# Cutting GpSimd's affine pass in four pieces an image instead of two, in a group-normalised binary 3x3 convolution

## The chip, the cores and the metric

The kernel runs on one core of a Trainium2 chip. The metric is the device time of one launch in microseconds (us). The kernel before took 517.06 us as the median of three runs (516.23 to 517.08). Engine names follow the profile: PE is TensorE, PEld its weight load, DVE is VectorE, ACT is ScalarE, POOL is GpSimd, SP is SyncE, which issues the loads and stores.

## The reference

The input is 64 images of 128 channels by 56 x 56 pixels in float32. Each is group-normalised (32 groups of 4 channels), and the layer is then a pre-activation binary convolution with a residual, added to the input once more:

```
g   = group_norm(x)                      # 32 groups, eps 1e-5
y   = conv3x3(sign(g), scale * sign(w))  # scale: mean |w| of an output channel
y   = batch_norm_inference(y)            # gamma, beta, mean, var of a channel
out = x + y + g
```

Since g is (x - m) * r with the mean m and the reciprocal deviation r of the group, x + g and batch norm's shift together are one affine function of x for each channel: x * (1 + r) + (shift - m * r). Only the convolution's sums then remain to be added, each multiplied by one factor of its output channel.

## The kernel before

The images go in 32 pairs (`n`). The two images of a pair (`h` = 0 and 1) lie side by side in one of six buffers `xt`; the result is formed in place there and stored from there.

For every pair, ScalarE takes the signs of both images (`s`, line 326). VectorE packs the two sign images into one number per pixel, 3072 times the second plus the first, in two halves of 28 rows: `pack(n, 0)` and `pack(n, 1)`, line 484, `pk`. TensorE convolves the packed image (line 384, seven chunks of eight rows, nine taps each, into `conv`), so one convolution serves two images. ScalarE reads the second image's sums out of `conv` (line 336, `bot`), TensorE subtracts them again (line 393), and VectorE adds both to the output: `finish_first` (line 492, reads `conv` and `xt`) and `finish_second` (line 500, reads `bot` and `xt`), each for a group of four chunks (1792 pixels) and a group of three (1344 pixels).

The statistics of the next pairs run beside this: ScalarE sums the first image and its squares (lines 314 and 319), VectorE does the second image with seven bn_stats and an aggregation (lines 462 and 468), GpSimd spreads them over the groups (`spread`, line 281), a small matmul sums them (line 371), and VectorE aggregates them (line 477).

GpSimd works out the affine function's two numbers per channel in five tiny instructions (lines 256 to 263, 128 x 2 elements each) and then applies it in place to both images: `scale(n, 0)` and `scale(n, 1)`, line 273, `tensor_scalar` with multiply and add. Each image is cut in `JP` pieces of `JN` pixels. Each piece raises the semaphore `scaled`. `finish_first` of a pair waits until the first image's pieces are done, `finish_second` until all of the pair's are. Before its last piece of a pair, GpSimd waits until VectorE has done the first packing of the next pair (`packed`, line 271).

There is no scheduler: each engine executes its own queue in the order in which the code writes it. VectorE's order in the round of pair n is: group aggregation (n+1), bn_stats and aggregation (n+2), finish of the last three chunks of pair n-1 (first, then second image), `pack(n+1, 0)`, finish of the first four chunks of pair n (first, then second image), `pack(n+1, 1)`. GpSimd's order is: the five tiny instructions (n), the pieces of image 0, the pieces of image 1, `spread` (n+2).

Of the kernel before, what the change touches and what calls it, by code (L numbers as in the profile page):

```python
# [20 lines left out]
def gn_binary_conv_kernel(nc: bass.Bass, x: bass.AP, weight: bass.AP, gamma: bass.AP, beta: bass.AP,  # L21
# [30 lines left out]
    DPIECES = HW // PIECE  # L52
    TUP = 2 * DPIECES

    JP = 2
    JN = HW // JP
    WP = W + 2
    TURNS = 4
    assert CHUNKS == 7 and CHUNK <= 512 and DPIECES * PIECE == HW and JP * JN == HW

# [5 lines left out]
    def there(n):  # L66
        return 0 <= n < P

    def groups(n):
        return GRL if n == P - 1 else GR  # L70
# [4 lines left out]
    with ExitStack() as ctx:  # L75
# [147 lines left out]
        @block.gpsimd  # L223
        def _(pool):
            count = [0]

            def chain(ins):
                count[0] += 1
                ins.then_inc(pool_step, 1)
                pool.wait_ge(pool_step, count[0])  # L230

            chain(pool.memset(ident[:, :], 0.0))
            pool.affine_select(out=ident[:, :], in_=ident[:, :], compare_op=ALU.not_equal, fill=1.0, base=0,
                               pattern=[[-1, C]], channel_multiplier=1).then_inc(ident_ready, 1)

            chain(pool.memset(same[:, :, :], 1.0))
            chain(pool.affine_select(out=same[:, :, :], in_=same[:, :, :], compare_op=ALU.is_ge, fill=0.0, base=0,
                                     pattern=[[-CG, GROUPS], [0, CG]], channel_multiplier=1))
            pool.affine_select(out=same[:, :, :], in_=same[:, :, :], compare_op=ALU.is_ge, fill=0.0, base=CG - 1,
                               pattern=[[CG, GROUPS], [0, CG]], channel_multiplier=-1).then_inc(same_ready, 1)  # L240
            chain(pool.memset(halfneg[:, :], -0.5))
            chain(pool.memset(gneps[:, :], GN_EPS))
            chain(pool.memset(one[:, :], 1.0))
            def normalization():
                pool.wait_ge(bn_loaded, 64)
                chain(pool.tensor_scalar(bnvare[:, :], bn[:, 3:4], BN_EPS, None, ALU.add))
                chain(pool.tensor_tensor(bnr[:, :], bnvare[:, :], halfneg[:, 0:1], ALU.pow))
                chain(pool.tensor_tensor(inv[:, :], bnr[:, :], bn[:, 0:1], ALU.mult))
                chain(pool.tensor_tensor(minv[:, :], inv[:, :], bn[:, 2:3], ALU.mult))
                chain(pool.tensor_tensor(obias[:, 0:1], bn[:, 1:2], minv[:, :], ALU.subtract))  # L250
                pool.tensor_tensor(obias[:, 1:2], bn[:, 1:2], minv[:, :], ALU.subtract).then_inc(bn_ready, 1)
                pool.wait_ge(bn_ready, 1)

            def parameters(n):
                pool.wait_ge(group_ready, 2 * (n + 1))
                pool.tensor_tensor(vare[:, :], group[n % 2][:, :, 1], gneps[:, :], ALU.add).then_inc(vare_ready, 1)  # L256
                pool.wait_ge(vare_ready, n + 1)
                pool.tensor_tensor(rstd[:, :], vare[:, :], halfneg[:, :], ALU.pow).then_inc(rstd_ready, 1)  # L258
                pool.wait_ge(rstd_ready, n + 1)
                pool.tensor_tensor(mr[:, :], group[n % 2][:, :, 0], rstd[:, :], ALU.mult).then_inc(mr_ready, 1)  # L260
                pool.tensor_tensor(xscale[:, :], rstd[:, :], one[:, :], ALU.add).then_inc(affine_ready, 1)
                pool.wait_ge(mr_ready, n + 1)
                pool.tensor_tensor(xbias[:, :], obias[:, :], mr[:, :], ALU.subtract).then_inc(affine_ready, 1)
                pool.wait_ge(affine_ready, 2 * (n + 1))

            def scale(n, h):
                pool.wait_ge(signed, 2 * n + h + 1)
                for q in range(JP):
                    if h == 1 and q == JP - 1 and there(n + 1):

                        pool.wait_ge(packed, PKN * (n + 1) + 1)
                    part = xt[n % NB][:, h, q * JN:(q + 1) * JN]
                    pool.tensor_scalar(part, part, xscale[:, h:h + 1], xbias[:, h:h + 1], ALU.mult, ALU.add)\  # L273
                        .then_inc(scaled, 1)

            def spread_out(n):
                if n >= 1:
                    pool.wait_ge(summed, n)
                pool.wait_ge(act_square, n + 1)
                pool.wait_ge(chan_ready, n + 1)  # L280
                pool.tensor_tensor(spread[:, :, :, :], chan[n % 2][:, :, :].unsqueeze(2).to_broadcast([C, 2, CG, 3]),  # L281
                                   place[:, :].unsqueeze(1).unsqueeze(3).to_broadcast([C, 2, CG, 3]), ALU.mult)\
                    .then_inc(spread_ready, 1)

            pool.wait_ge(place_ready, 1)
            spread_out(0)
            normalization()
            spread_out(1)
            for n in range(P):
                parameters(n)  # L290
                scale(n, 0)
                scale(n, 1)
                if there(n + 2):
                    spread_out(n + 2)
# [127 lines left out]
        def _(dve):  # L422
# [64 lines left out]
            def finish_first(n, g):  # L487
                lo, hi = groups(n)[g]
                dve.wait_ge(scaled, 2 * JP * n + JP)
                dve.wait_ge(top_ready, G * n + g + 1)  # L490
# [4 lines left out]
            def finish_second(n, g):  # L495
                lo, hi = groups(n)[g][0] * CHUNK, groups(n)[g][1] * CHUNK
                dve.wait_ge(scaled, 2 * JP * (n + 1))
                dve.wait_ge(bot_ready, G * n + g + 1)
# [57 lines left out]
```

## Time and profile before

| | |
|---|---|
| median of three runs | 517.06 us |
| profiled execution | 516.31 us, of which the profile's span is 514.6 us |
| PE busy | 480.8 us (93% of the span) |
| DVE busy | 479.9 us (93%) |
| ACT busy | 462.6 us (90%) |
| POOL busy | 357.9 us (70%) |
| bytes moved | 206.54 MB, mean 401 GB/s; the load and store queue fills 95.3% of the DMA engines' time |
| TensorE's granted clock | 0.999 of full speed |

Three engines and the DMA engines are each busy for more than nine tenths of the time; GpSimd is the least busy. Busy time counts an instruction from its start to its end, so an instruction that has started and is held up counts as busy. In the lists below a row gives the start and the duration of an instruction, or of several merged ones with their count (x3); in square brackets stands the idle time ahead of it and what ended it.

### The profile page before, as it was taken

The page shows a single profiled execution, that of the slowest core. Times are in us where ns is not written, and L with a number is a line of the kernel's source. Part 1 is how long each engine was busy: PE and PEld are TensorE (multiplying, and loading weights), DVE is VectorE, ACT ScalarE, POOL GpSimd, SP SyncE. Part 2 cuts the span into 40 slices and gives each one's busy share as a digit, 9 for nine tenths or more (in the row PEclk, how much of TensorE's full clock was granted, in tenths as well). Part 3 has the DMA queues.
Part 4 walks back from the last instruction along what each step waited for, and adds up shares of the span by engine and source line. Part 5 has one row for each costly group of instructions (what it writes and reads, how often), then busy time and mean ns, then how long its engine had stood idle before and what let it go on. Part 6 is the DMA issues. An engine that isn't in the chain of part 4 may idle for free.

```text
span 514.6 us, 6639 instructions
## 1 busy us (share of the span) xinstructions
PE 480.8 (93%) x2313; PEld 405.6 (79%) x2313; DVE 479.9 (93%) x537; ACT 462.6 (90%) x262; POOL 357.9 (70%) x338
## 2 busy tenths in 40 slices
PE   0079999999999999999999999999999999999995
PEld 0078888888888888888888888888878888887884
DVE  1668999999999999999999999999999999999876
ACT  4899999999999999999999999999899898989721
POOL 1157767678767677887767778776767876666882
PEclk9999999999999999999999999999999999999999
DMA  8999895999999999999999999999999999996678
GB/s 293 427 427 397 321 426 225 391 404 430 428 428 427 432 428 422 429 426 430 426 430 426 428 426 432 427 431 425 426 420 432 428 427 428 430 427 283 251 325 332
DMA packets 20336, 206.54 MB, mean 401 GB/s; under 512 B 2768, under 2 KB 3024, under 8 KB 4432
## 3 DMA queue, kind: packets, MB, share of 16 engines
q1 hardware_dynamic: 19728, 206.12, 95.3%
q8 instruction: 19, 0.31, 0.2%
q10 hardware_dynamic: 576, 0.00, 0.1%
q14 instruction: 13, 0.11, 0.1%
HBM read 103.35 MB, written 102.76 MB: 401 GB/s over the span
## 4 chain that ended last, share of the span: by engine, by line
DVE 57%; DMA 24%; PE 10%; issue 6%; ACT 2%; DVEq 1%; SPq 1%; ACTq 0%
DVE tuples L462 16%; DVE xt L500 15%; DMA out_dram<-xt 15%; DVE pk L484 13%; DVE xt L492 11%; DMA xt<-in_x_dram 9%; PE conv L384 9%; DVE group L477 1%; ACT s L326 1%; PE conv L393 1%; ACT junk L314 1%; SPq L174 0%; DVEq L75 0%; SPq L179 0%; DVE chan L468 0%
## 5 line engine op out<-in xcount | busy, mean ns | idle before, releaser
L384 PE MATMUL conv<-pk,wT 128*128 128x448 f32 x2016 | 455.6, 380 | 11.0 <-DVE pk L484 9.1
L384 PEld LDWEIGHTS conv<-pk,wT 128*128 128x128 f32 x2016 | 378.0, 189 | 59.9 <-issue 13.0
L273 POOL TENSOR_SCALAR xt<-xt,xscale,xbias 128x1568 f32<-128x1568 f32 x128 | 213.5, 1682 | 112.4 <-DVE pk L484 109.1
L326 ACT ACTIVATE s<-xt,group 128x3136 fp8e4<-128x3136 f32 x64 | 182.8, 2904 | 5.8 <-DVE group L477 4.1
L462 DVE BATCH_NORM_STATS2 tuples<-xt 128x6 f32<-128x448 f32 x224 | 119.8, 605 | 7.6 <-DMA xt<-in_x_dram 7.6
L500 DVE SCALAR_TENSOR_TENSOR xt<-bot,oscale,xt 128x1792 f32<-128x1792 f16 (+1 forms) x66 | 123.0, 1863 | 0.7 <-POOL xt L273 0.5
L492 DVE SCALAR_TENSOR_TENSOR xt<-conv,oscale,xt 128x1792 f32<-128x1792 f32 (+1 forms) x66 | 116.7, 1768 | 6.3 <-PE conv L393 6.2
L336 ACT ACTIVATE bot<-conv 128x1792 f16<-128x1792 f32 (+1 forms) x66 | 94.3, 1428 | 24.4 <-PE conv L384 24.4
L484 DVE SCALAR_TENSOR_TENSOR pk<-s 128x1568 fp32r<-128x1568 fp8e4 x64 | 114.1, 1784 | 2.1 <-ACT s L326 2.1
L314 ACT ACTIVATE junk<-xt 128x3136 fp8e4<-128x3136 f32 x32 | 90.2, 2819 | 10.9 <-DMA xt<-in_x_dram 8.5
L319 ACT ACTIVATE junk<-xt,chan 128x3136 fp8e4<-128x3136 f32 x32 | 92.9, 2904 | 0.0
L258 POOL TENSOR_TENSOR rstd<-vare,halfneg 128x2 f32<-128x2 f32 x32 | 68.5, 2139 | 2.5
L393 PE MATMUL conv<-bot,negb 128*128 128x448 f16 x224 | 53.8, 355 | 0.2 <-ACT bot L336 0.2
L393 PEld LDWEIGHTS conv<-bot,negb 128*128 128x128 f16 x224 | 16.6, 98 | 24.8 <-ACT bot L336 8.2
L256 POOL TENSOR_TENSOR vare<-group,gneps 128x2 f32<-128x2 f32 x32 | 33.4, 1043 | 0.2 <-issue 0.2
L281 POOL TENSOR_TENSOR spread<-chan,place 128x24 f32<-128x24 f32 x32 | 7.5, 235 | 27.3 <-DVE chan L468 15.1
L260 POOL TENSOR_TENSOR mr<-group,rstd 128x2 f32<-128x2 f32 x32 | 22.0, 687 | 2.5
L371 PEld LDWEIGHTS small<-spread,same 128*128 128x128 f32 x64 | 12.6, 198 | 11.0 <-issue 9.6
L371 PE MATMUL small<-spread,same 128*128 128x24 f32 x64 | 10.0, 235 | 9.4 <-POOL spread L281 9.4
L477 DVE BATCH_NORM_AGGREGATE group<-small 128x2 f32<-128x12 f32 x64 | 9.3, 186 | 5.4 <-PE small L371 4.1
L468 DVE BATCH_NORM_AGGREGATE chan<-tuples 128x2 f32<-128x42 f32 x32 | 11.0, 345 | 1.1
L362 PE MATMUL conv<-ident,xt 128*128 128x128 bf16 x9 | 1.1, 309 | 8.2 <-ACT xt L303 8.2
(38 smaller groups left out, 38.3 us busy)
## 6 DMA issues: line engine op xcount, KB each, us to landing
xt<-in_x_dram SPq DMA_DIRECT2D x64, 1568.0 KB, 15.0
out_dram<-xt SPq DMA_DIRECT2D x60, 1568.0 KB, 15.0
out_dram<-xt SPq DMA_DIRECT2D x6, 448.0 KB, 2.6
out_dram<-xt SPq DMA_DIRECT2D x2, 896.0 KB, 4.3
out_dram<-xt SPq DMA_DIRECT2D x2, 672.0 KB, 3.2
xt<-in_L_conv_weight_dram SPq DMA_DIRECT2D x1, 576.0 KB, 4.7
out_dram<-xt SPq DMA_DIRECT2D x2, 224.0 KB, 2.5
bn<-in_L_conv_gamma_dram ACTq DMA_DIRECT2D x1, 0.5 KB, 4.9
```

Of the source, the lines that this page charges most:

```text
L258: pool.tensor_tensor(rstd[:, :], vare[:, :], halfneg[:, :], ALU.pow).then_inc(rstd_ready, 1)
L273: pool.tensor_scalar(part, part, xscale[:, h:h + 1], xbias[:, h:h + 1], ALU.mult, ALU.add)\
L314: act.activation(junk[:, :], xt[b][:, 0, :], ACT.Copy, saturate=False, scale=1.0 / HW, accum_out=chan[n % 2][:, 0, 1:2]).then_inc(act_mean, 1)
L319: act.activation(junk[:, :], xt[n % NB][:, 0, :], ACT.Square, saturate=False, scale=-1.0, bias=chan[n % 2][:, 0, 1:2], accum_out=chan[n % ...
L326: act.activation(s[:, h, :, :].rearrange("c h w -> c (h w)"), xt[n % NB][:, h, :], ACT.Sign, saturate=False, scale=-1.0, bias=group[n % 2] ...
L336: act.activation(bot[:, lo * CHUNK:hi * CHUNK].rearrange("o (q m) -> o q m", q=hi - lo), conv[:, lo:hi, 0:CHUNK], ACT.Copy, scale=TICK / ( ...
L384: last = pe.matmul(conv[:, c, 0:CHUNK], wT[:, t, :], pk[n % 2][:, c * ROWS + ky:(c + 1) * ROWS + ky, kx:kx + W], start=(t == 0), stop=(t = ...
L393: last = pe.matmul(conv[:, c, 0:CHUNK], negb[:, :], bot[:, c * CHUNK:(c + 1) * CHUNK], start=False, stop=True, skip_group_check=True)
L462: last = dve.bn_stats(tuples[n % 2][:, 2 * i:2 * i + 2, :].rearrange("c k j -> c (k j)"), xt[b][:, 1, i * PIECE:(i + 1) * PIECE])
L484: dve.scalar_tensor_tensor(out=pk[n % 2][:, 1 + lo:1 + hi, 1:1 + W], in0=s[:, 1, lo:hi, :], scalar=B, in1=s[:, 0, lo:hi, :], op0=ALU.mult, ...
L492: dve.scalar_tensor_tensor(out=part, in0=conv[:, lo:hi, 0:CHUNK], scalar=oscale[0][:, 0:1], in1=part, op0=ALU.mult, op1=ALU.add).then_inc( ...
L500: dve.scalar_tensor_tensor(out=part, in0=bot[:, lo:hi], scalar=oscale[1][:, 0:1], in1=part, op0=ALU.mult, op1=ALU.add).then_inc(bot_done, 1)
```

## The change

`JP`, the number of pieces of an image, goes from 2 to 4, and `JN`, the pixels of a piece, from 1568 to 784. The wait for the next pair's first packing, which stood ahead of the last piece of the second image (`JP - 1`), now stands ahead of its third piece (`JP // 2`). The counts that VectorE waits for on `scaled` are written with `JP` and follow. The names and the order of the other engines' instructions are as before.

```diff
-    JP = 2
+    JP = 4
     JN = HW // JP
...
             def scale(n, h):
                 pool.wait_ge(signed, 2 * n + h + 1)
                 for q in range(JP):
-                    if h == 1 and q == JP - 1 and there(n + 1):
+                    if h == 1 and q == JP // 2 and there(n + 1):
 
                         pool.wait_ge(packed, PKN * (n + 1) + 1)
                     part = xt[n % NB][:, h, q * JN:(q + 1) * JN]
```

GpSimd's queue for one pair before, from the first piece to the first tiny instruction of the next pair (`xt` is the pair's buffer, `vare` the first tiny result, and in brackets stand the semaphores waited for):

```order
L273 TENSOR_SCALAR xt<-xt,xscale,xbias 128x1568 [waits signed,affine_ready]
L273 TENSOR_SCALAR xt<-xt,xscale,xbias 128x1568
L273 TENSOR_SCALAR xt<-xt,xscale,xbias 128x1568 [waits signed]
L273 TENSOR_SCALAR xt<-xt,xscale,xbias 128x1568 [waits packed]
L281 TENSOR_TENSOR spread<-chan,place 128x24 [waits chan_ready,act_square,summed]
L256 TENSOR_TENSOR vare<-group,gneps 128x2 [waits group_ready]
```

The same stretch of GpSimd's queue after the change:

```order
L273 TENSOR_SCALAR xt<-xt,xscale,xbias 128x784 [waits signed,affine_ready]
L273 TENSOR_SCALAR xt<-xt,xscale,xbias 128x784 x3
L273 TENSOR_SCALAR xt<-xt,xscale,xbias 128x784 [waits signed]
L273 TENSOR_SCALAR xt<-xt,xscale,xbias 128x784
L273 TENSOR_SCALAR xt<-xt,xscale,xbias 128x784 [waits packed]
L273 TENSOR_SCALAR xt<-xt,xscale,xbias 128x784
L281 TENSOR_TENSOR spread<-chan,place 128x24 [waits chan_ready,act_square,summed]
L256 TENSOR_TENSOR vare<-group,gneps 128x2 [waits group_ready]
```

Four instructions have become eight. The wait for `packed` stands ahead of the same pixel as before, the middle of the second image: one piece of 1568 followed it, now two pieces of 784 do. Three pieces stood ahead of it, now six.

## Rows read from the trace of the kernel before

**Rows 1.** The page's busy time, and its chain of work that ended last.

```profile
PE 480.8 (93%) x2313; PEld 405.6 (79%) x2313; DVE 479.9 (93%) x537; ACT 462.6 (90%) x262; POOL 357.9 (70%) x338
...
DVE 57%; DMA 24%; PE 10%; issue 6%; ACT 2%; DVEq 1%; SPq 1%; ACTq 0%
```

**Rows 2.** Timeline of VectorE, one round (start us, us, engine, line, operation).

```profile
236.77 2.08 DVE L500 SCALAR_TENSOR_TENSOR xt<-bot,oscale,xt 128x1792 f32<-128x1792 f16 x1
238.76 1.78 DVE L484 SCALAR_TENSOR_TENSOR pk<-s 128x1568 fp32r<-128x1568 fp8e4 x1
...
246.31 1.83 DVE L500 SCALAR_TENSOR_TENSOR xt<-bot,oscale,xt 128x1344 f32<-128x1344 f16 x1
248.06 1.78 DVE L484 SCALAR_TENSOR_TENSOR pk<-s 128x1568 fp32r<-128x1568 fp8e4 x1
249.77 2.07 DVE L492 SCALAR_TENSOR_TENSOR xt<-conv,oscale,xt 128x1792 f32<-128x1792 f32 x1
251.76 2.08 DVE L500 SCALAR_TENSOR_TENSOR xt<-bot,oscale,xt 128x1792 f32<-128x1792 f16 x1
253.76 1.78 DVE L484 SCALAR_TENSOR_TENSOR pk<-s 128x1568 fp32r<-128x1568 fp8e4 x1
```

**Rows 3.** Timeline of GpSimd over the same round.

```profile
236.89 2.01 POOL L256 TENSOR_TENSOR vare<-group,gneps 128x2 f32<-128x2 f32 x1
...
241.32 0.20 POOL L261 TENSOR_TENSOR xscale<-rstd,one 128x2 f32<-128x2 f32 x1
241.47 0.20 POOL L263 TENSOR_TENSOR xbias<-obias,mr 128x2 f32<-128x2 f32 x1
241.78 4.96 POOL L273 TENSOR_SCALAR xt<-xt,xscale,xbias 128x1568 f32<-128x1568 f32 x3
249.94 1.68 POOL L273 TENSOR_SCALAR xt<-xt,xscale,xbias 128x1568 f32<-128x1568 f32 x1 [3.21 <-DVE pk L484]
...
251.77 0.20 POOL L256 TENSOR_TENSOR vare<-group,gneps 128x2 f32<-128x2 f32 x1
```

**Rows 4.** Timeline of GpSimd, then of VectorE, over the next round.

```profile
256.00 4.97 POOL L273 TENSOR_SCALAR xt<-xt,xscale,xbias 128x1568 f32<-128x1568 f32 x3
...
261.19 1.61 DVE L500 SCALAR_TENSOR_TENSOR xt<-bot,oscale,xt 128x1344 f32<-128x1344 f16 x1
```

**Rows 5.** Timeline of GpSimd, then of VectorE, in the last pair.

```profile
501.33 2.98 POOL L273 TENSOR_SCALAR xt<-xt,xscale,xbias 128x1568 f32<-128x1568 f32 x1
...
500.05 2.72 DVE L500 SCALAR_TENSOR_TENSOR xt<-bot,oscale,xt 128x1344 f32<-128x1344 f16 x1
...
504.35 1.15 DVE L500 SCALAR_TENSOR_TENSOR xt<-bot,oscale,xt 128x896 f32<-128x896 f16 x1 [0.51 <-POOL xt L273]
```

**Rows 6.** Timeline of VectorE: group aggregation in the rounds of pairs 1 and 30.

```profile
47.39 0.29 DVE L477 BATCH_NORM_AGGREGATE group<-small 128x2 f32<-128x12 f32 x2 [0.50 <-PE small L371]
...
481.31 0.29 DVE L477 BATCH_NORM_AGGREGATE group<-small 128x2 f32<-128x12 f32 x2
```

**Rows 7.** Waits from 100 us on (us in total, times, longest us).

```profile
POOL xt L273 <- DVE pk L484: 95.0, 27, 4.4
...
PEld conv L393 <- ACT bot L336: 7.2, 27, 0.7
...
DVE tuples L462 <- DMA xt<-in_x_dram: 2.5, 4, 0.7
```

**Rows 8.** Groups of GpSimd's instructions by form (busy us, mean ns | idle before).

```profile
L281 POOL TENSOR_TENSOR spread<-chan,place 128x24 f32<-128x24 f32 x32 | 7.5, 235 | 27.3 <-DVE chan L468 15.1 <-ACT junk L319 9.0 <-issue 2.9
L263 POOL TENSOR_TENSOR xbias<-obias,mr 128x2 f32<-128x2 f32 x32 | 6.2, 195 | 0.0
...
L246 POOL TENSOR_SCALAR bnvare<-bn 128x1 f32<-128x1 f32 x1 | 0.2, 233 | 0.0
L236 POOL MEMSET same<- 128x128 f32 x1 | 0.2, 207 | 0.0
...
L241 POOL MEMSET halfneg<- 128x2 f32 x1 | 0.1, 100 | 0.0
```

## The prediction

> **What bounds the kernel now.** I read the page first: three engines stand at nine tenths and VectorE carries 57% of the chain that ended last [rows 1]. So I took VectorE's timeline over one steady pair, beside GpSimd's over the same pair. The reader should look at where one engine's instructions end and the other's begin.
>
> VectorE has no gap in that pair. From the end of one second packing (238.76 + 1.78 = 240.54) to the end of the next (253.76 + 1.78 = 255.54) are 15.00 us [rows 2]. Over 29 rounds, from the aggregation at 47.39 to that at 481.31, the mean is 433.92 / 29 = 14.96 us [rows 6]. TensorE has some room: before it takes the sums out, its weight load waits 7.2 us in 27 rounds for ScalarE, 0.27 us a round [rows 7]. Memory is close behind: VectorE waits for loads only 2.5 us in all, four times, after 100 us [rows 7].
>
> GpSimd is busy for 70% and waits 95.0 us for the packing [rows 1, 7], yet it is not free. Line 500, with two inputs in SBUF, takes 1.61 us when the pieces are over (256.00 + 4.97 = 260.97, start 261.19) [rows 4], and 1.83 us when they run on until 241.78 + 4.96 = 246.74; it then ends at 248.14, 1.40 us after them [rows 2, 3]. In the last pair it takes 2.72 us, and the GpSimd piece queued at 501.33 takes 2.98 us instead of 4.96 / 3 = 1.65 [rows 3, 5]. That piece began as its predecessor ended, and VectorE, already waiting, went first. So line 500 and GpSimd's pieces exclude each other, whole instruction by whole instruction; the packing on line 484 has two SBUF inputs as well, and the kernel keeps the pieces away from it; line 492, which reads `conv` and `xt`, runs beside a piece (249.77 and 249.94) [rows 2, 3].
>
> The Trainium skill, SBUF — State Buffer, section Who interferes with whom, says that a VectorE instruction with two SBUF inputs and a GpSimd instruction that reads SBUF take turns for whole instructions, whichever issues first. The rows agree, and the rule itself speaks for smaller pieces, since the longest hold gets shorter; that is the third rival.
>
> **What the change moves.** The wait for the packing keeps its place, the middle of the second image; only the cuts are new. No semaphore is weakened, and VectorE still waits for the whole image. The change adds four instructions a pair, 128 in all, and no DMA. The work per pixel stays; what is added is the fixed cost o of one more instruction, four times a pair.
>
> **The size of o.** No row shows a piece of 784, so I bound it.
> - From below: tiny instructions follow each other every 0.15 us (241.32 to 241.47) [rows 3]; a part of that may hide behind a piece, so 0.03 stays as the lower end.
> - From above: a memset of 128 elements takes 207 ns, one of 2 elements 100 ns [rows 8], which is 0.85 ns an element. At that pace 1568 elements take 1.33 us of the 1.65, and o is 0.31 (an estimate from these rows).
> - Between: the spread of 24 elements with two inputs takes 235 ns, the tiny one with 2 elements 195 ns [rows 8]: 1.8 ns an element, 0.9 for each input, and o = 1.65 - 1.42 = 0.23. The one tensor_scalar on a single element takes 233 ns [rows 8].
>
> I take 0.23, the row of the same operation. Six pieces then take 4.96 + 3 x 0.23 = 5.65 us instead of 4.96, two pieces 1.65 + 0.23 = 1.88 instead of 1.65.
>
> The Trainium skill, GPSIMD Engine Reference, section 3.1, puts short one-input bodies at 1.03 cycles an element, which by its 1.2 GHz is 1.35 us for 1568 elements; by it o would be 0.30 (an estimate from that page), near the upper end.
>
> **Two windows, both full.** GpSimd has two stretches a pair in which VectorE leaves it alone. The first begins with the tiny instructions behind the second packing and ends at line 500 with 1344 pixels. In the round of rows 4 line 500 starts 261.19 - 255.54 = 5.65 us after the packing [rows 2, 4]. The pieces there start 0.46 us after it (256.00) and end in time; in the round of rows 3 they start 1.24 us after it (241.78 - 240.54) and end late, by the 0.22 us of 1.83 against 1.61 [rows 2 to 4]. The trace alternates between the two.
>
> Whether they start early or late is settled by the first tiny instruction, line 256. It was held for 2.01 us, to the end of line 500, where it started 0.12 us after it (236.89 and 236.77), and a late start followed; it got through in 0.20 us where it started 0.01 us after (251.77 and 251.76), and an early start followed [rows 2 to 4]. After the change the two pieces of the second window end 0.23 us later. Line 500 waits for them and starts 0.04 us after (501.33 + 2.98 = 504.31, then 504.35) [rows 5], line 256 starts 0.15 us after (251.77 against 249.94 + 1.68 = 251.62) [rows 3]: 0.11 us behind line 500, so it is held in every round. Every round starts late.
>
> With a late start six pieces end 1.24 + 5.65 = 6.89 us after the packing, against the 5.65 at which line 500 wants to start. The second window has room for 1.92 us (packing ends at 249.84, line 500 starts at 251.76) [rows 2]; 0.10 + 1.88 + 0.04 = 2.02 are needed.
>
> So VectorE and GpSimd come to wait for each other all the way round, and the round is a sum of rows 2 to 5: late start 1.24; six pieces 5.65; line 500 from there 1.40; first packing 1.70 (to 249.84); start of GpSimd 0.10; two pieces 1.88; line 500 behind them 0.04 + 2.08; second packing 1.70 (253.84 to 255.54). That is 15.79 us, in general 14.87 + 4 x o. If VectorE gets in between the fifth and the sixth piece, as it did at 501.33, the sixth runs later and the sum stays.
>
> **The sum.** 15.79 - 14.96 = 0.83 us a round, times 29 = 24.1 us. The 2.5 us of waits for loads go, since a round of 15.79 us leaves the loads more time; they are inside the 14.96, so they are counted. In the last pair eight pieces run in a row, and line 500 already waited 0.51 us for the fourth there [rows 5]. The late start (0.8) and 4 x 0.23 = 0.9 push that by 1.7 us, and behind it VectorE has a few tenths of slack; I take 2 us between 0 (TensorE late as well) and 3. The profiled execution took 516.31 us, of which 514.6 are the span: 516.31 + 24.1 + 2 = 542.4. The median of the runs is 0.75 above that execution, so 543.2, or 543 us.
>
> TensorE, ScalarE and the DMA queue are costed at nothing: their rounds fit in 15.0 us now and get 15.8. They start to idle; no new work covers them.
>
> **Rivals.**
> - *A dearer instruction.* o = 0.31 by the memsets: round 16.11, (16.11 - 14.96) x 29 = 33.3, 2.5 at the end, 516.31 + 35.8 + 0.75 = 553 us. For it: pieces of 1.65 us at a pace of 0.85 ns. Against: a memset reads nothing.
> - *A cheap instruction.* o between 0.05 and 0.15, since queued pieces overlap in their fixed part. At 0.15 the round is 15.47: 14.8 + 1.5, 533 us; at 0.05 the round is 15.07, 3.2 us of which loads now waited for cover 2.5: 518 us. For it: the pitch of 0.15. Against: pieces ahead follow at their full duration, 4.96 for three, with no overlap to be seen.
> - *VectorE gets in earlier.* Half pieces shorten what line 500 waits for. It decides where o is below 0.03: the 14.87 + 4 x o then no longer exceeds 14.96. The price is a gain: 0.22 us in every second round, 15 x 0.22 = 3.3 us, and 0.5 at the end, of which memory, 2.5 us behind, lets about 1.5 through: 515 us. For it: line 500's 1.83 and 2.72. Against: a shorter hold does not shorten the sum of pieces that has to pass before `scaled` is full.
> - *The change does nothing*, because the wait stands at the same pixel and DMA hides the rest: about 517 us, for o near 0.03.
>
> **How the numbers follow.** Forecast with o from 0.15 to 0.28: 0.60. Dearer: 0.18. Cheap: 0.12. VectorE in earlier: 0.05. Nothing: 0.05. About 0.2%, 1 us, is what a measurement of this kernel tells from no change. The cheap case counts as slower but for 0.01, so slower 0.89, same 0.06, faster 0.05. The forecast's own range is 533 to 549; to leave no more than two in ten out I go from 519 to 555, which takes in the upper bound of o and all but the lower end of the cheap case.
>
> **What would show it.** In the profile after: 256 pieces on line 273 at about 0.94 us; line 500 with 1344 pixels at 2.3 to 2.8 us or the packing behind it longer by as much; line 256 held for about 2 us in every round, never 0.20; rounds of 15.8 us without alternation; no wait of bn_stats for loads. Wrong if the pieces take 0.83 us, or if line 256 still gets through in every second round and the rounds stay near 15.0.

## The result and the profile after

The changed kernel takes 544.31 us in the median of four runs (543.81 to 544.77) against 517.07 for the kernel before, a ratio of 1.0529 (95% interval 1.0516 to 1.0543). It is 27 us slower; 543 had been predicted. Its profiled execution took 544.77 us with a span of 543.0, 28.4 more than the 514.6 before.

The busy line of the page, to be held against [rows 1]:

```profile
PE 486.6 (90%) x2313; PEld 405.1 (75%) x2313; DVE 486.6 (90%) x537; ACT 460.4 (85%) x262; POOL 491.6 (91%) x466
```

GpSimd is now the busiest by its records. Of the 133.7 us that it gained only about 42 are work (256 x 0.984 - 128 x 1.64, an estimate from the start-to-start times of the pieces in the two traces); the rest is being held up. The rows that show where a round goes are VectorE's and GpSimd's timeline over one round (they answer to [rows 2, 3]; start us, us, engine, line):

```profile
252.31 1.79 DVE L484 SCALAR_TENSOR_TENSOR pk<-s 128x1568 fp32r<-128x1568 fp8e4 x1
...
259.70 1.99 DVE L500 SCALAR_TENSOR_TENSOR xt<-bot,oscale,xt 128x1344 f32<-128x1344 f16 x1
261.61 1.78 DVE L484 SCALAR_TENSOR_TENSOR pk<-s 128x1568 fp32r<-128x1568 fp8e4 x1
263.31 2.07 DVE L492 SCALAR_TENSOR_TENSOR xt<-conv,oscale,xt 128x1792 f32<-128x1792 f32 x1
266.18 2.08 DVE L500 SCALAR_TENSOR_TENSOR xt<-bot,oscale,xt 128x1792 f32<-128x1792 f16 x1 [0.80 <-POOL xt L273]
268.19 1.79 DVE L484 SCALAR_TENSOR_TENSOR pk<-s 128x1568 fp32r<-128x1568 fp8e4 x1
```

```profile
255.32 4.93 POOL L273 TENSOR_SCALAR xt<-xt,xscale,xbias 128x784 f32<-128x784 f32 x5
...
260.24 3.95 POOL L273 TENSOR_SCALAR xt<-xt,xscale,xbias 128x784 f32<-128x784 f32 x1
264.17 1.01 POOL L273 TENSOR_SCALAR xt<-xt,xscale,xbias 128x784 f32<-128x784 f32 x1
265.14 1.00 POOL L273 TENSOR_SCALAR xt<-xt,xscale,xbias 128x784 f32<-128x784 f32 x1
...
266.29 2.03 POOL L256 TENSOR_TENSOR vare<-group,gneps 128x2 f32<-128x2 f32 x1
```

Read them side by side. The second packing ends at 252.31 + 1.79 = 254.10, and the pieces start at 255.32, late, by 1.22 us. Five pieces are done at 260.24. Line 500 had been started at 259.70 and had to wait for the fifth (1.99 us instead of 1.61). The sixth piece, queued at 260.24, then waits for line 500 (to 261.69) and for the packing as well (to 263.39) and ends 0.80 us later, at 264.19. The two pieces behind the packing follow, and VectorE, which had finished line 492 at 265.38, stands still for 0.80 us until they are through. Line 256 then starts 0.11 us behind line 500 and is held for 2.03 us. The next second packing ends at 268.19 + 1.79 = 269.98, a round of 15.88 us.

The waits from 100 us on (us in total, times, longest us) answer to [rows 7]:

```profile
ACT s L326 <- DVE group L477: 40.4, 26, 2.2
...
DVE xt L500 <- POOL xt L273: 24.9, 28, 2.8
```

VectorE waits for GpSimd in every round, and ScalarE for VectorE in most; in the kernel before, the same two waits came to 0.5 us, in one place, and to 2.6 us. The waits for loads from that time on are gone from the list. Line 256 tells the same in one line of each trace (duration ns: least, median, most), first of after, where it is held in all its 32 rounds but the first and the last, then of before:

```profile
L256 POOL TENSOR_TENSOR vare<-group,gneps x32: 189/2030/2059, 29.9 to 519.6; 128x2 f32<-128x2 f32 x32
```

```profile
L256 POOL TENSOR_TENSOR vare<-group,gneps x32: 190/207/2102, 30.0 to 491.5; 128x2 f32<-128x2 f32 x32
```

The 28.4 us of the span divide by the two aggregations that [rows 6] shows for before. Their rows after:

```profile
48.07 0.29 DVE L477 BATCH_NORM_AGGREGATE group<-small 128x2 f32<-128x12 f32 x2 [0.47 <-issue]
...
507.65 0.28 DVE L477 BATCH_NORM_AGGREGATE group<-small 128x2 f32<-128x12 f32 x2
```

0.7 us are lost ahead of the first (48.07 against 47.39), 25.7 in the 29 rounds between (459.58 against 433.92, so 15.85 us a round instead of 14.96), and 2.1 behind the second (35.35 against 33.29).

### The profile page after: what moved, and what is told of

Read it like the earlier page. It is cut to its first block and busy times, and to the rows that moved or that the text cites. A ratio compares the mean times of both kernels' runs of the same rounds, so it can differ in the third digit from the quotient of the medians.

```text
span 543.0 us, 6767 instructions
## 1 busy us (share of the span) xinstructions
PE 486.6 (90%) x2313; PEld 405.1 (75%) x2313; DVE 486.6 (90%) x537; ACT 460.4 (85%) x262; POOL 491.6 (91%) x466
## 5 line engine op out<-in xcount | busy, mean ns | idle before, releaser
L384 PE MATMUL conv<-pk,wT 128*128 128x448 f32 x2016 | 461.8, 382 | 30.7 <-DVE xt L492 21.5
L273 POOL TENSOR_SCALAR xt<-xt,xscale,xbias 128x784 f32<-128x784 f32 x256 | 338.1, 1339 | 9.4 <-DVE pk L484 6.0
L500 DVE SCALAR_TENSOR_TENSOR xt<-bot,oscale,xt 128x1792 f32<-128x1792 f16 (+1 forms) x66 | 130.0, 1972 | 26.6 <-POOL xt L273 26.5
L258 POOL TENSOR_TENSOR rstd<-vare,halfneg 128x2 f32<-128x2 f32 x32 | 66.7, 2084 | 2.5
L256 POOL TENSOR_TENSOR vare<-group,gneps 128x2 f32<-128x2 f32 x32 | 61.4, 1919 | 0.0
L260 POOL TENSOR_TENSOR mr<-group,rstd 128x2 f32<-128x2 f32 x32 | 7.2, 224 | 2.5
```

What stands on the lines that cost most here:

```text
L384: last = pe.matmul(conv[:, c, 0:CHUNK], wT[:, t, :], pk[n % 2][:, c * ROWS + ky:(c + 1) * ROWS + ky, kx:kx + W], start=(t == 0), stop=(t = ...
L500: dve.scalar_tensor_tensor(out=part, in0=bot[:, lo:hi], scalar=oscale[1][:, 0:1], in1=part, op0=ALU.mult, op1=ALU.add).then_inc(bot_done, 1)
```

## The experiments

Theory A is that of the prediction: the pieces and VectorE's instructions with two inputs in SBUF take turns, and an extra piece costs its fixed time wherever the window is already full. The rivals are named in each expectation. In the kernels with a list of pieces the code stands two lines further down: their lines 502, 494, 486 and 275 are lines 500, 492, 484 and 273 of the others; in the kernels with memsets, line 499 is line 500. Where a list of pieces is given, the waits on `scaled` count its pieces.

**Only the first window cut finer.** Image 0 in four pieces, image 1 in two.

```diff
-    JP = 2
+    CUTS = [[784, 784, 784, 784], [1568, 1568]]   # wait ahead of the last
```

> Only the first window is cut finer: image 0 in four pieces of 784, image 1 in two of 1568 with the wait ahead of the second (six pieces a pair). Theory A (GpSimd and VectorE take turns for the port; each extra piece adds 0.32 us where a window is already full): the second window is as before, so line 256 still gets through and the pieces start early, 0.46 us after the packing; 4 x 0.98 + 1.65 = 5.58 us then end about 0.2 us after line 500 wants to start; round about 14.85, memory sets the pace, 515 to 520 us. Rival B (each extra piece costs the same wherever it stands, a quarter of the 27 us): two extra pieces, 530 us. Rival C (the late start in every round is what costs, the pieces little): no late start here, 517 us.

517.73 us, ratio 1.0018 (1.0008 to 1.0028). Two of the four extra instructions cost 0.8 us, not 13. GpSimd's and VectorE's timeline:

```profile
252.08 0.19 POOL L256 TENSOR_TENSOR vare<-group,gneps 128x2 f32<-128x2 f32 x1
...
256.31 5.61 POOL L275 TENSOR_SCALAR xt<-xt,xscale,xbias 128x784 f32<-128x784 f32 x5
...
261.46 1.86 DVE L502 SCALAR_TENSOR_TENSOR xt<-bot,oscale,xt 128x1344 f32<-128x1344 f16 x1
```

Line 256 gets through (0.19), the pieces start early, 5.61 us of them fit but for 0.25 us (1.86 against 1.61). Rival B is out: the cost depends on where the piece stands.

**Only the second window cut finer.**

```diff
-    JP = 2
+    CUTS = [[1568, 1568], [1568, 784, 784]]   # wait ahead of the first 784
```

> Only the second window is cut finer: image 0 in two pieces of 1568, image 1 in 1568, then the wait, then 784 and 784 (five pieces a pair). A: line 500 with 1792 pixels waits about 0.2 us for the second half piece, line 256 is held in every round, pieces start 1.22 us after the packing, line 500 with 1344 pixels loses 0.33 us; round about 15.2, 522 to 525 us. B: one extra piece, 524 us. C: the late start is there in every round, so most of the loss is there: 538 to 544 us.

523.72 us, ratio 1.0127 (1.0106 to 1.0148): 6.8 us for one piece. As A had it, line 256 is held (median 2032 ns) and line 500 with 1344 pixels takes 1.98 us. Rival C alone is out: a late start in every round, with whole pieces in the first window, costs 7 us and not 21 or more. Rival B's 524 us fit this run as well; what speaks against it is the run before.

**Fewer pieces.** Image 0 whole.

```diff
-    JP = 2
+    CUTS = [[3136], [1568, 1568]]   # wait ahead of the last
```

> Fewer pieces than before: image 0 in one piece of 3136, image 1 in two of 1568 (three a pair). A: the first window has 0.32 us more room, line 500 with 1344 pixels waits no more (1.61 us in every round), but loads bound the rounds at about 15.2 us soon: 514.5 to 517 us, hardly to be told from before. B: one piece less, 510 us. C: as before, 517 us.

516.77 us, ratio 0.9996 (0.9985 to 1.0007). It can't be told from before. Ahead of the last pair, line 500 with 1344 pixels takes 1.61 us as expected, in every round but one. In that one it takes 1.79 us (at 261.86): the spread starts 0.44 us after the last piece and falls behind line 500, and the pieces start later still; the profile does not name what the spread waited for. Line 256 is held in most rounds here (median 2010 ns against 207 before), and the time is the same: where the pieces still end in time, a late start costs nothing, which speaks against rival C again. No version here beats the kernel before.

**Eight pieces an image.**

```diff
-    JP = 4
+    JP = 8
```

> Eight pieces an image (392 pixels), the wait ahead of the fifth of image 1. It gives the fixed cost by itself: by 1.65 and 0.98 us for 1568 and 784 pixels a piece is 0.32 + 0.844 ns a pixel, so 0.65 us here. A: round 1.22 + 8 x 0.65 + 1.45 + 1.70 + 0.47 + 7 x 0.65 + 0.04 + 2.08 + 1.72 = 18.5 us, 615 to 630 us. B: twelve extra pieces at 6.8 us each, 598 us. C: the late start is there already, little more than 544 us.

623.65 us, ratio 1.2065 (1.2035 to 1.2095). The fixed cost can be read from two neighbouring pieces:

```profile
251.18 0.67 POOL L273 TENSOR_SCALAR xt<-xt,xscale,xbias 128x392 f32<-128x392 f32 x1
...
251.83 0.67 POOL L273 TENSOR_SCALAR xt<-xt,xscale,xbias 128x392 f32<-128x392 f32 x1
```

0.65 us from start to start for 392 pixels, 0.98 for 784 in the changed kernel (255.32 to 260.24, five pieces) and 1.64 for 1568 in the kernel before (starts at 241.78, 243.42 and 245.06): within 0.01 us a straight line of 0.844 ns a pixel and 0.32 us a piece. The round came out as computed, 18.4 us (from the end of one second packing, 249.96, to that of the next, 268.36), though seven pieces and not eight passed ahead of line 500: the eighth, queued 0.16 us after line 500, was held for 3.60 us, through the packing too, and eight more came behind it. TensorE's mean granted clock was 0.958 in this run; its sums were there before VectorE's last wait, 2.15 us for the pieces, so the clock is no term of this round.

**The wait one piece later.** The change's first hunk without its second.

```diff
-                    if h == 1 and q == JP // 2 and there(n + 1):
+                    if h == 1 and q == JP - 1 and there(n + 1):
```

> Four pieces an image as in the change, but the wait stays ahead of the last piece, so seven pieces stand ahead of it and one behind. A: the sixth piece is held through line 500 and the packing anyway, so the seventh comes behind both without any wait and the order in time is that of the changed kernel: 543 to 546 us. Rival D (the place of the wait matters): the seventh piece gets in ahead of the packing in some rounds and holds it 0.8 to 1.0 us, up to 29 us more, 555 to 573 us, or the wait it saves is a gain, 535 us.

Three runs took 524.21 to 524.31 us, ratio 1.0143 (1.0126 to 1.0160), and one, the profiled one, took 544.21 and is left out of that ratio. The long profile has the order of the changed kernel in most rounds, as A expected. The short runs were in no expectation: a gain, as rival D had it, but twice as large. So the same kernel ran again.

> The kernel with the late wait once more, for a profile of its short runs (524.2 us three times, 544.2 us once, the profiled one). A, mended: the order has two lasting forms. Long: line 256 held by line 500 in every round, pieces start 1.2 us after the packing, sixth piece carried past line 500 and packing, round 15.85 us. Short: line 256 gets through, pieces start 0.46 us after the packing, the sixth piece is done ahead of line 500, the two behind the packing are queued and need no start, round 15.2 us. A short profile should show line 256 at a median of 0.20 us and no wait of line 500 with 1792 pixels for GpSimd. Rival G (something outside the kernel): the same order in short and long runs, everything a little longer.

Four runs from 523.89 to 524.86 us, ratio 1.0144 (1.0127 to 1.0161), the profiled one among them. VectorE and GpSimd:

```profile
256.49 2.08 DVE L500 SCALAR_TENSOR_TENSOR xt<-bot,oscale,xt 128x1792 f32<-128x1792 f16 x1
...
265.88 2.16 DVE L500 SCALAR_TENSOR_TENSOR xt<-bot,oscale,xt 128x1344 f32<-128x1344 f16 x1
```

```profile
256.50 0.19 POOL L256 TENSOR_TENSOR vare<-group,gneps 128x2 f32<-128x2 f32 x1
...
260.72 9.82 POOL L273 TENSOR_SCALAR xt<-xt,xscale,xbias 128x784 f32<-128x784 f32 x7
```

Line 256 starts 0.01 us after line 500 and gets through, the pieces start 0.45 us after the packing (258.49 + 1.78 = 260.27), the sixth holds line 500 (2.16 us), and line 500 with 1792 pixels does not wait at all. From one line 500 of 1344 pixels to the next (250.70 to 265.88) are 15.18 us. Same program, two lasting orders, 15.2 and 15.9 us a round; rival G is out. The mean granted clock does not tell them apart, 0.996 in the long run and 0.995 in the short one. Which one a run falls into is settled by hundredths of a microsecond at line 256. The two traces of this kernel agree within 0.03 us until they part at 74 us, first the long run, then the short one:

```profile
74.34 2.07 DVE L500 SCALAR_TENSOR_TENSOR xt<-bot,oscale,xt 128x1792 f32<-128x1792 f16 x1
...
74.36 2.11 POOL L256 TENSOR_TENSOR vare<-group,gneps 128x2 f32<-128x2 f32 x1
```

```profile
74.32 2.07 DVE L500 SCALAR_TENSOR_TENSOR xt<-bot,oscale,xt 128x1792 f32<-128x1792 f16 x1
...
74.33 0.19 POOL L256 TENSOR_TENSOR vare<-group,gneps 128x2 f32<-128x2 f32 x1
```

0.02 us behind line 500 it is held, 0.01 us behind it gets through. The twelve traces of this case agree: line 256 got through wherever it started at most 0.01 us behind line 500 with 1792 pixels, and was held wherever it started 0.05 us or more behind it; at 0.02 and 0.03 us both occur.

With the wait ahead of the third piece of image 1, two pieces have to be started behind the packing. In the second experiment, which has that too, line 500 starts only when they are done, line 256 follows 0.11 us behind it (256.38 against 256.27) and is held in every round. The four runs of the changed kernel all took the long time; with the wait one piece later, seven of eight runs took the short one. The second hunk, which the prediction took to change nothing, is thus what shuts out the short order, as far as these runs show: about 20 of the 27 us.

**Six halves ahead of the wait, a whole piece behind it.**

```diff
-    JP = 2
+    CUTS = [[784, 784, 784, 784], [784, 784, 1568]]   # wait ahead of the last
```

> All six pieces ahead of the wait are halves, the one behind it is a whole piece of 1568 (seven a pair): the first window as in the change, the second as before. A, mended: line 256 gets through, pieces start 0.46 us after the packing and end at 6.36, line 500 with 1344 pixels is held 0.5 us; round 0.46 + 5.90 + 1.45 + 1.70 + 1.92 + 2.08 + 1.70 = 15.2 us, 521 to 526 us. Rival B (each extra piece a quarter of the 27 us): 537 us. If the sixth piece is carried past the packing instead: late starts, 540 us or more.

522.80 us, ratio 1.0113 (1.0098 to 1.0129), median of line 256 198 ns. The first window is cut as in the changed kernel and costs 6 us. The remaining 21 us come with cutting the whole piece of the second window into two. By itself that cut cost 6.8 us (second experiment), so the two cuts cost more together than apart.

**Nothing to take turns for.** The pieces become memsets, sixteen an image; the affine pass is left out by that.

```diff
-    JP = 4
+    JP = 16
...
-                    pool.tensor_scalar(part, part, xscale[:, h:h + 1], xbias[:, h:h + 1], ALU.mult, ALU.add)\
-                        .then_inc(scaled, 1)
+                    pool.memset(part, 0.5).then_inc(scaled, 1)
```

> The pieces are replaced by memsets of the same places, sixteen an image (196 pixels each), so GpSimd writes for about as long (6.3 to 10 us a round against 7.9) but reads nothing from SBUF in them; the affine pass is left out by that. Wait in the middle of image 1 as in the change. A: nothing to take turns for, line 500 with 1344 pixels at 1.61 us in every round, rounds near VectorE's own 14.7 to 15.0 and then memory's pace: 514 to 521 us, however long GpSimd is busy. Rival E (GpSimd's time as such sets the round, turns or not): 530 to 560 us.

518.75 us, ratio 1.0032 (1.0020 to 1.0044). The 24 memsets of the first window took 4.96 us, no longer than the old pieces, so this run says little about rival E. With 32 an image the lengths match those of the changed kernel:

> The memsets again, now 32 an image (98 pixels each), so that GpSimd writes as long a round as the changed kernel's pieces take (about 7.9 us: 5.9 ahead of the wait, 2.0 behind); the affine pass is left out by that. A: line 500 with 1344 pixels stays at 1.61 us though GpSimd writes beside it; line 500 with 1792 waits 0.2 us for the last memset, so rounds of 14.9 to 15.2: 517 to 523 us. Rival E (GpSimd's time as such): 540 to 546 us, as in the changed kernel.

519.48 us, ratio 1.0047 (1.0030 to 1.0064). GpSimd's and VectorE's timeline:

```profile
256.51 5.89 POOL L273 MEMSET xt<- 128x98 f32 x48
264.37 2.01 POOL L273 MEMSET xt<- 128x98 f32 x16 [1.97 <-DVE pk L483]
...
261.00 1.61 DVE L499 SCALAR_TENSOR_TENSOR xt<-bot,oscale,xt 128x1344 f32<-128x1344 f16 x1
```

GpSimd is at work until 262.40, line 500 starts at 261.00 and takes its 1.61 us; GpSimd keeps its pace beside it (37 memsets started up to 261.00, the other 11 in the 1.40 us after). GpSimd has the same length of work as in the changed kernel and the time is 25 us less; rival E is out. The Trainium skill, SBUF — State Buffer, section Who interferes with whom, says that a VectorE instruction with two SBUF inputs does not contend with a GpSimd instruction that only writes; these rows agree.

**A shorter late start.** The power of line 258 becomes a product, so the reciprocal deviation is left out.

```diff
-                pool.tensor_tensor(rstd[:, :], vare[:, :], halfneg[:, :], ALU.pow).then_inc(rstd_ready, 1)
+                pool.tensor_tensor(rstd[:, :], vare[:, :], halfneg[:, :], ALU.mult).then_inc(rstd_ready, 1)
```

> The changed kernel with the power in line 258 replaced by a product, so the reciprocal deviation is left out; of the 0.70 us of that instruction about 0.5 goes. It stands between the end of the second packing and the first piece, in the closed round. A: the round falls by about 0.5 us from 15.88, 29 x 0.5 = 14.5 us, 528 to 532 us. Rival F (the tiny instructions run beside VectorE's statistics and cost nothing, only the pieces count): 544 us.

535.91 us, ratio 1.0369 (1.0352 to 1.0387): 8.4 us less than the changed kernel, not 14.5. Rival F is out, yet A's size was off too. VectorE and GpSimd:

```profile
255.56 1.61 DVE L500 SCALAR_TENSOR_TENSOR xt<-bot,oscale,xt 128x1344 f32<-128x1344 f16 x1
257.09 2.51 DVE L484 SCALAR_TENSOR_TENSOR pk<-s 128x1568 fp32r<-128x1568 fp8e4 x1
```

```profile
255.57 2.39 POOL L273 TENSOR_SCALAR xt<-xt,xscale,xbias 128x784 f32<-128x784 f32 x1
```

The sixth piece is queued 0.01 us after line 500 here, waits for it (to 257.17), and is done at 257.96, ahead of the packing, which is held instead (2.51 us). The start does come 0.5 us earlier (250.68, after a packing that ends at 249.96: 0.72 us instead of 1.22), but the two pieces behind the packing must now be started anew, and nothing of the round is hidden behind line 500 and the packing together: 15.54 us in this round (249.96 to 265.50), not 15.38.

## Why the prediction was right or wrong

- *VectorE and GpSimd take turns and no engine by itself is the limit:* borne out. With pieces that read nothing the loss is gone, at the same length of GpSimd's work (519.48 against 544.31).
- *The fixed cost o = 0.23 us:* mis-sized. Three sizes give 0.32, which was the bound from the memsets (0.31 there; its own 1.65 - 1.33 is 0.32); the row of the same operation, a single element in 233 ns, was too low. The rule of the Trainium skill that the prediction weighed (GPSIMD Engine Reference, section 3.1, 1.03 cycles an element) came to an estimate of 0.30; the measured 0.844 ns is 1.01 cycles at its 1.2 GHz, so rows and rule agree within 2%.
- *"If VectorE gets in between the fifth and the sixth piece ... the sum stays":* wrong. With o = 0.32 the sum 14.87 + 4 x o would be 16.15 us a round; 15.88 were measured. The sixth piece is carried past line 500 and the packing, and 0.18 us of its 0.98 passes while it waits (it ends 0.80 us after the packing); and GpSimd needs no 0.10 us to start behind the packing. These two make up the 0.27 but for 0.01. The prediction also took it that whichever issues first goes first; by the records the sixth piece started 1.37 us ahead of the packing (260.24 against 261.61) and came behind it. An o too small by 0.09, four times, and a hidden part not seen, 0.27, nearly cancelled. That the time came out within 1.3 us of the forecast is in that part luck: with the measured o the prediction's own sum gives (16.15 - 14.96) x 29 = 34.5 us for the rounds and about 554 us in all, its rival of a dearer instruction.
- *Line 256 held in every round, late starts, no alternation:* borne out by the median of 2030 ns, 30 rounds of 32, and the pieces' start at 1.22 us. What decides it is finer than the prediction's 0.01 against 0.12 us: 0.01 against 0.02.
- *"The wait for the packing keeps its place ... only the cuts are new":* true of the pixel, wrong as a judgement of cost. With one half behind the wait seven of eight runs took 524 us and one 544; with two, all four took 544.
- *Where VectorE waits:* 2.3 to 2.8 us were forecast for line 500 with 1344 pixels, or a longer packing. It took 1.99, and the wait appeared at line 500 with 1792 pixels, 0.80 us a round.
- *The rounds and the end:* 24.1 us were forecast for 29 rounds, 25.7 measured; 2 at the end, 2.1 measured; 0.7 ahead of the first round was left out.
- *The waits for loads go:* they do. Of the rivals, "VectorE gets in earlier" did happen, at the end of the fifth piece, but did not pay: what it gains there it waits for at `scaled` later.

Open stays what decides whether a held piece goes ahead of the packing (queued 0.01 us after line 500, with the product) or behind it (queued 0.54 us after, in the changed kernel). The piece queued 0.16 us after, with eight pieces an image, went behind as well. No run was made to tell the rule.

## What to carry to other kernels

Where GpSimd shares its access to SBUF with VectorE, count the two as one resource in the stretches where they meet, and fit GpSimd's work into the stretches that VectorE leaves free; here cutting it finer added 0.32 us a piece and bought nothing, as both stretches were full. Look for the tiny instruction that just gets through: here one that started 0.01 or 0.02 us behind another decided over 0.7 us a round. A loop of such waits can have two lasting orders, so time a variant more than once before its profile is believed.

## What the runs showed of the hardware

- GpSimd's tensor_scalar with two scalars a partition, in float32 from SBUF to SBUF: 0.32 us and 0.844 ns an element a partition (from start to start at 392, 784 and 1568 elements). Memsets follow each other faster: 0.123 us at 98 elements (5.89 / 48).
- A GpSimd instruction that reads SBUF and finds VectorE in an instruction with two SBUF inputs may be held through the next one of that kind as well: 3.95 us for a piece of 0.98 that was queued 0.54 us after it.
- About 0.18 us of a held piece's 0.98 had passed when it was let in (an estimate: it ended 0.80 us after VectorE's packing).
- A tiny GpSimd instruction (line 256) that started at most 0.01 us behind line 500, an instruction of VectorE with two inputs in SBUF, got through in 0.2 us; from 0.05 us on it was held, for about 2 us (twelve traces).
